# Final feed-forward: rows turned by transposing DMAs, two buffers for each stage, the second product three steps behind

**Profile.** How to read it: one execution, slowest core, us unless ns; L and a number is a source line. 1 busy time by engine, 2 the same in 40 slices (tenths; PEclk the granted TensorE clock), 3 DMA queues, 4 the chain that set the end, 5 groups by cost and what they waited for, 6 DMA issues and landing times.

```text
span 828.0 us, 8950 instructions
## 1 busy us (share of the span) xinstructions
PE 664.3 (80%) x2374; PEld 326.5 (39%) x2391; DVE 648.5 (78%) x817; ACT 316.1 (38%) x507; POOL 273.4 (33%) x221
## 2 busy tenths in 40 slices
PE   3105769989889988987967968869799937999996
PEld 2102333443334444443434534434355413445453
DVE  6999999999993232599899998898961129999993
ACT  4122323333223632332233332232232127877873
POOL 4443234353440730242432243223300066444210
PEclk9999989999999999997998879789799969999999
DMA  8636743433600435135124363451622052231111
GB/s 238 209 113 213 261 140 104 152 108 103 228 2 25 166 121 196 38 103 203 56 98 128 127 220 120 166 202 52 233 72 77 21 99 47 55 72 38 38 39 39
DMA packets 65871, 97.67 MB, mean 118 GB/s; under 512 B 7088, under 2 KB 23472, under 8 KB 65840
## 3 DMA queue, kind: packets, MB, share of 16 engines
q1 hardware_dynamic: 46656, 62.42, 22.4%
q10 hardware_dynamic: 15600, 26.49, 9.6%
q0 software_dynamic: 3584, 8.39, 4.7%
HBM read 72.38 MB, written 24.90 MB: 117 GB/s over the span
## 4 chain that ended last, share of the span: by engine, by line
DVE 45%; PE 32%; DMA 10%; issue 6%; ACT 3%; POOL 2%; ACTq 1%; DVEq 1%; POOLq 0%
PE bank L943 12%; DMA work<-slot_rows 8%; DVE den L1103 6%; PE bank L971 5%; DVE sc L1293 4%; DVE kk L1072 4%; PE bank L901 4%; DVE bwd_d L1088 3%; DVE bwd_n L1088 3%; DVE num L1087 3%; PE bank L834 3%; DVE den L1087 3%; PE bank L913 3%; PE bank L883 3%; DVE den L1092 2%
## 5 line engine op out<-in xcount | busy, mean ns | idle before, releaser
L943 PE MATMUL bank<-wexp,work 128*128 x368 | 179.9, 635 | 0.1
L486 POOL TENSOR_TENSOR den<-den,kk 128x512 f32<-128x512 f32 x32 | 43.8, 1367 | 307.2 <-DVE num L1095 307.2
L1103 DVE RECIPROCAL den<-den 128x512 f32<-128x512 f32 x32 | 107.3, 3353 | 1.1
L943 PEld LDWEIGHTS bank<-wexp,work 128*128 128x128 f32 x368 | 73.6, 206 | 85.7 <-issue 85.7
L566 ACT ACTIVATE kk<-kk 128x1024 f32<-128x1024 f32 x32 | 33.8, 1056 | 151.8 <-DVE kk L1072 151.8
L971 PE MATMUL bank<-wexp,heT 128*128 x184 | 82.8, 593 | 1.4 <-ACT xk L700 1.4
L1142 DVE SCALAR_TENSOR_TENSOR work<-work,bank 128x512 f32<-128x512 f32 x39 | 26.6, 683 | 67.5 <-ACT work L689 52.9
L913 PE MATMUL bank<-region,wexp 128*128 128x512 f32 x128 | 64.2, 648 | 11.1 <-DVE region L1181 11.1
L883 PE MATMUL bank<-region,wexp 128*128 128x512 f32 x128 | 62.0, 630 | 3.8 <-DVE work L1142 3.7
L1034 PE MATMUL bank<-region,wexp 128*128 128x512 bf16 x255 | 57.9, 379 | 8.3 <-ACT wexp L791 5.4
L901 PE MATMUL bank<-wexp,region 128*128 128x512 f32 x128 | 59.7, 610 | 3.5 <-DVE region L1181 3.1
(11 more groups left out here) (151 smaller groups left out, 1117.5 us busy)
## 6 DMA issues: line engine op xcount, KB each, us to landing
work<-in_L_ffn_w_dram SPq DMA_DIRECT2D x32, 256.0 KB, 3.9
wexp<-in_L_ffn_gate_w_dram SPq DMA_DIRECT2D x8, 1024.0 KB, 5.2
wexp<-in_L_ffn_up_w_dram SPq DMA_DIRECT2D x8, 1024.0 KB, 10.3
wexp<-in_L_ffn_down_w_dram SPq DMA_DIRECT2D x8, 1024.0 KB, 13.3
slot_rows<-work SPq DMA_DIRECT2D x24, 256.0 KB, 4.2
tx<-in_L_ffn_w_dram ACTq DMA_DIRECT2D x24, 256.0 KB, 3.6
work<-slot_rows ACTq DMA_DIRECT2D x23, 256.0 KB, 3.8
slot_out<-xk ACTq DMA_DIRECT2D x23, 256.0 KB, 2.0
```

Source lines behind the costliest of these rows:

```text
L943: last = mm(ps[:, :], xeT[:, p, k, :], wexp[:, bass.ds(at + (m_ * KC + k) * F, F)], start=k == 0, stop=k == KC - 1)
L1103: st.mark(v_.reciprocal(den[:, p], den[:, p]))
```

**Starting point.**

| quantity | before |
|---|---|
| time of three runs, us | 825.32 (824.76 to 827.15) |
| span of the profiled execution, us | 828.0 |
| mean granted TensorE clock, share of full | 0.934 |
| PE busy, us (share of span) | 664.3 (80%) |
| DVE busy | 648.5 (78%) |
| ACT busy | 316.1 (38%) |
| POOL busy | 273.4 (33%) |
| DMA moved | 97.67 MB, mean 118 GB/s |
| L1293, DVE, 32 times between 640 and 828 us | 37.7 us, mean 1,213 ns |
| L785, ACT, 32 times | 38.0 us, mean 1,234 ns |
| L778, ACT, 64 times | 38.7 us, mean 683 ns |

**Computes.**

```python
def _bitlinear(x, w):
    rms = rsqrt(max(mean(w * w), EPS))
    w_quant = clip(round(w * rms), -1.0, 1.0) / rms
    scale = 127.0 / max(max(abs(x), axis=-1, keepdims=True), EPS)
    x_quant = clip(round(x * scale), -128.0, 127.0) / scale
    return einsum('bsd,fd->bsf', x_quant, w_quant)
h = _bitlinear(x, w1)                # 512 -> 2048
h = gelu(h, approximate=False)
out = _bitlinear(h, w2)              # 2048 -> 512
...
x = x + out
```

**Modification.** The transposed rows come no longer from PE and PSUM (but for the first two tiles' input rows). SP issues a transposing DMA from one SBUF buffer to another, for the input row (128 x 512 bf16) and the hidden row (128 x 2048 bf16). The rounded hidden row, its transposed form and the second product's bank get two buffers. PE does the second product of tile t - 3 after the hidden product of tile t. ACT puts the two halves of the scaling of tile t - 1 between the gelus of tile t, and DVE orders its work anew. The loops over tiles are written out in full. Left out below: the semaphores' names, and parts of the old lists, which the functions above show.

```diff
         q1T = late(12, 1).bitcast(BF16).rearrange("p (a k t) -> p a k t", a=2, k=KC)
-        q2 = late(13, 2).bitcast(BF16)
-        q2T = late(15, 2).bitcast(BF16).rearrange("p (g t) -> p g t", g=KG)
-        fin = late(17, 2).rearrange("p (a c) -> p a c", a=2)
+        q2 = late(13, 4).bitcast(BF16).rearrange("p (a f) -> p a f", a=2)
+        q2T = late(17, 4).bitcast(BF16).rearrange("p (a g t) -> p a g t", a=2, g=KG)
+        fin = late(21, 2).rearrange("p (a c) -> p a c", a=2)
         HPS = bank[0:4]
-        QPS = bank[4][:, :].bitcast(BF16)
-        TPS = [bank[5][:, :].bitcast(BF16), bank[6][:, :].bitcast(BF16)]
-        OPS = bank[7]
+        OPS = bank[4:6]
+        QPS = bank[6][:, :].bitcast(BF16)
...
@@ -434,13 +432,34 @@
                     sp.dma_start(dst[:, j], src[e].rearrange("(k p) f -> p k f", p=P)).then_inc(s_wl, 16)
                 sp.wait_ge(s_wl, 48 * (e + 1))
 
-            with sp.Fori(0, NT // 2) as i:
-                for a in range(2):
-                    sp.wait_ge(s_fin, i * 2 + (a + 2))
-                    sp.dma_start(out_v[bass.ds(i * 2 + a, 1)].rearrange("o p c -> (o p) c"),
-                                 fin[:, a]).then_inc(s_store[a], 16)
+            def turn_1(t):
+
+                sp.wait_ge(s_q1, t + 1)
+                sp.wait_ge(s_hh, 4 * (t - 1))
+                sp.dma_start(q1T[:, t % 2], q1[:, t % 2], transpose=True).then_inc(s_q1T[t % 2], 16)
+
+            def turn_2(t):
+                sp.wait_ge(s_q2, 2 * t + 2)
+                if t >= 2:
+                    sp.wait_ge(s_out, t - 1)
+                sp.dma_start(q2T[:, t % 2], q2[:, t % 2], transpose=True).then_inc(s_q2T[t % 2], 16)
+
+            def store(t):
+                sp.wait_ge(s_fin, t + 1)
+                sp.dma_start(out_v[t], fin[:, t % 2]).then_inc(s_store[t % 2], 16)
+
+            for t in range(NT):
+                if t + 2 < NT:
+                    turn_1(t + 2)
+                if t >= 1:
+                    turn_2(t - 1)
+                if t >= 4:
+                    store(t - 4)
+            turn_2(NT - 1)
+            for t in range(NT - 4, NT):
+                store(t)
             for a in range(2):
-                sp.wait_ge(s_store[a], 16 * (NT // 2 + 1))
+                sp.wait_ge(s_store[a], 16 * NT // 2)
 
 
         @block.gpsimd
...
@@ -761,61 +780,49 @@
...
+            def tanh_1(t):
...
+            def gelu(t, j):
+                act.wait_ge(s_hh, 4 * t + j + 1)
+                if t >= 2 and j == 0:
+                    act.wait_ge(s_q2, 2 * t - 2)
+                a_(gel[:, t % 2, j * 512:(j + 1) * 512], HPS[j][:, :], ACT.Gelu,
+                   scale=sc[:, t % 2, 4:5]).then_inc(s_gelu, 1)
+
+            def scale_2(t, h):
+                a = t % 2
                 act.wait_ge(s_amax, t + 1)
-                for h in range(2):
-                    a_(gel[:, a, h * 1024:(h + 1) * 1024], gel[:, a, h * 1024:(h + 1) * 1024], ACT.Identity,
-                       scale=sc[:, a, 6:7], bias=magic[:, 0:1]).then_inc(s_rnd, 1)
-
...
+                a_(gel[:, a, h * 1024:(h + 1) * 1024], gel[:, a, h * 1024:(h + 1) * 1024], ACT.Identity,
+                   scale=sc[:, a, 6:7], bias=magic[:, 0:1]).then_inc(s_rnd, 1)
+
+            def q1T_copy(t):
+                act.wait_ge(s_q1tr, t + 1)
+                a_(q1T[:, t].rearrange("p k t -> p (k t)"), QPS[:, 0:512], ACT.Copy).then_inc(s_q1Ta, 1)
+
+            tanh_1(0)
+            tanh_1(1)
+            tanh_1(2)
+            q1T_copy(0)
+            tanh_1(3)
+            q1T_copy(1)
+            for t in range(NT + 1):
+                if t < NT:
+                    gelu(t, 0)
+                    gelu(t, 1)
+                if t >= 1:
+                    scale_2(t - 1, 0)
+                if t < NT:
+                    gelu(t, 2)
+                if t >= 1:
+                    scale_2(t - 1, 1)
+                if t < NT:
+                    gelu(t, 3)
+                if t + 4 < NT:
+                    tanh_1(t + 4)
 
 
         @block.tensor
...
@@ -1005,66 +1012,47 @@
                        s + 2 < NS, s == NS - 1, [w2_unit(3, 3)] if s == NT else units_late(s - 1))
 
 
-            def q1_tr(t, a):
+            def q1_tr(t):
                 pe.wait_ge(s_q1, t + 1)
-                pe.wait_ge(s_q1T, t + 1)
-                four(QPS, lambda q: q1[:, a, q * P:(q + 1) * P], identb[:], s_q1tr)
-
-            def hidden(t, a, j):
-                pe.wait_ge(s_q1T, t + 2)
-                pe.wait_ge(s_gelu, t * 4 + (j + 1))
+                if t:
+                    pe.wait_ge(s_q1Ta, t)
+                four(QPS, lambda q: q1[:, t, q * P:(q + 1) * P], identb[:], s_q1tr)
+
+            def hidden(t, j):
+                if t < 2:
+                    pe.wait_ge(s_q1Ta, t + 1)
+                else:
+                    pe.wait_ge(s_q1T[t % 2], 16 * (t // 2))
+                if t:
+                    pe.wait_ge(s_gelu, 4 * (t - 1) + j + 1)
                 for k in range(KC):
-                    last = mm(HPS[j][:, :], q1T[:, a, k, :], w1T[:, k, j * 512:(j + 1) * 512],
+                    last = mm(HPS[j][:, :], q1T[:, t % 2, k, :], w1T[:, k, j * 512:(j + 1) * 512],
                               start=k == 0, stop=k == KC - 1)
                 last.then_inc(s_hh, 1)
 
-            def q2_tr(t):
-                pe.wait_ge(s_q2, t * 2 + 6)
-                pe.wait_ge(s_q2Ta, t + 1)
-                pe.wait_ge(s_q2Tv, t + 1)
+            def result(t):
+                pe.wait_ge(s_q2T[t % 2], 16 * (t // 2 + 1))
+                if t >= 2:
+                    pe.wait_ge(s_fin, t - 1)
                 for g in range(KG):
-                    last = tr(TPS[g // 8][:, g % 8 * P:(g % 8 + 1) * P], q2[:, g * P:(g + 1) * P], identb[:])
-                last.then_inc(s_q2tr, 1)
-
-            def result(t):
-                pe.wait_ge(s_q2Ta, t + 2)
-                pe.wait_ge(s_q2Tv, t + 2)
-                pe.wait_ge(s_fin, t + 1)
-                for g in range(KG):
-                    last = mm(OPS[:, :], q2T[:, g, :], w2T[:, g, :], start=g == 0, stop=g == KG - 1)
+                    last = mm(OPS[t % 2][:, :], q2T[:, t % 2, g, :], w2T[:, g, :], start=g == 0, stop=g == KG - 1)
                 last.then_inc(s_out, 1)
 
             pe.wait_ge(s_wT, NU)
-            def step_1(t, a):
-                at = lambda m: not isinstance(t, int) or 0 <= t + m < NT
-                if at(1):
+            q1_tr(0)
+            q1_tr(1)
+            for t in range(NT + 3):
+                if t < NT:
                     for j in range(4):
-                        hidden(t + 1, 1 - a, j)
-                if at(2):
-                    q1_tr(t + 2, a)
-                if at(-1):
-                    result(t - 1)
-                if at(0):
-                    q2_tr(t)
-
-            q1_tr(0, 0)
-            step_1(-1, 1)
-            step_1(0, 0)
-            with pe.Fori(0, 5) as i:
-                for a in range(2):
-                    step_1(i * 2 + (a + 1), 1 - a)
-            for t in range(11, NT + 1):
-                step_1(t, t % 2)
+                        hidden(t, j)
+                if t >= 3:
+                    result(t - 3)
 
 
         @block.vector
         def _(dve):
             st = Steps(dve, s_vstep)
             v_ = nc.vector
...
@@ -1272,81 +1260,75 @@
...
+            def round_2(t, h):
+                a = t % 2
+                dve.wait_ge(s_rnd, 2 * t + h + 1)
+                if t >= 2:
+                    dve.wait_ge(s_q2T[a], 16 * (t // 2))
+                v_.tensor_scalar(q2[:, a, h * 1024:(h + 1) * 1024], gel[:, a, h * 1024:(h + 1) * 1024],
+                                 MAGIC, 127.0, ALU.subtract, ALU.min).then_inc(s_q2, 1)
+
...
+            for t in range(NT + 4):
+                if t + 2 < NT:
+                    round_1(t + 2)
+                if t < NT:
+                    largest(t, 0)
+                if 1 <= t <= NT:
+                    round_2(t - 1, 0)
+                if t >= 4:
+                    finish(t - 4)
+                if 1 <= t <= NT:
+                    round_2(t - 1, 1)
+                if t < NT:
+                    largest(t, 1)
+                    scale_of(t)
```

More of the change, by code:

```diff
@@ L261, in build @@
         s_q1tr = sem("s_q1tr")
-        s_q1T = sem("s_q1T")
+        s_q1T = [sem("s_q1T0"), sem("s_q1T1")]
+        s_q1Ta = sem("s_q1Ta")
         s_hh = sem("s_hh")
@@ L269, in build @@
         s_q2 = sem("s_q2")
-        s_q2tr = sem("s_q2tr")
-        s_q2Ta = sem("s_q2Ta")
-        s_q2Tv = sem("s_q2Tv")
+        s_q2T = [sem("s_q2T0"), sem("s_q2T1")]
         s_out = sem("s_out")
@@ L760, in _ @@
             o_copy(NS - 1, (NS - 1) % 2, (NS - 1) // 2)
-            def tanh_1(t, a):
+            def tanh_1(t):
                 act.wait_ge(s_x1, t + 1)
-                if not isinstance(t, int) or t >= 2:
+                if t >= 2:
                     act.wait_ge(s_y1, t - 1)
[L768 to L781, removed]
-                act.wait_ge(s_amax, t + 1)
```

(83 more changed lines are left out.)

**Forecast.** DVE was taken to set the pace, with PE close behind at 7.2 us a tile. From 825.3 us, 13 came off for the steps and 1.5 were added at the start, tail even: 814 us, 8 times in 10 between 803 and 845.

**Outcome.** Slower: a run takes 2.5% more time than it did.

The kernel after the change takes 847.69 us (median of four runs, 843.11 to 850.97), against 826.24 us for the kernel before (four runs, 824.76 to 829.25). The ratio is 1.025, with a 95% interval from 1.0215 to 1.0293: it became slower by about 21 us. The profiled execution took 847.39 us by its own time, with a span of 845.6 us.

The account below looks back on a forecast made before the run.

Parts of the forecast that it names:

- the pace of a step: DVE's work for one tile in the last stage: from 8.59 us to about 7.5, 13 us gained over some 13 steps.
- The copy's term: The copy L1318 comes off DVE: 0.68 us less a step, leaving 7.9 us.
- The rival named as strongest, a slow transposing DMA: Two transposing DMAs a step, 640 KB in one queue: 11 us a step, about 860 us; slower overall got 0.31.
- The contention with GpSimd: L1296 on DVE takes 1.00 us while GpSimd multiplies, 0.17 after; half of the 0.83 us counted as saved.
- The start: Before the first gelu, ACT must do the fourth tile's tanh, which waits for a gather: about 1.5 us lost.
- The tail: After the last reduction, 13.3 us before: a second product drops out, a 512 KB transposing DMA of 6 us enters; about even.

**Why the prediction was wrong.**

**The main cause.** The kernel is 21 us slower because the rewrite closed a loop of waits between VectorE and ScalarE. DVE's scaling and rounding of the input row of tile t + 2 was moved to the head of its step. In it stands a wait for all four gelus of tile t, because the scale that they read is overwritten there. ACT's third and fourth gelu of tile t were at the same time put behind the two halves of the scaling of tile t - 1, which wait for DVE's last result of the step before. So ACT runs scaling, gelu, scaling, gelu while DVE, after 1.1 us of work, stands idle for 2.69 us: in 13 steps 35.0 us, and 36.9 us with a wait of 2.00 us in the first tile. With a separate scale column for each tile, and thus without the wait, the kernel took 811.66 us instead of 847.69; with the gelus in a row and the wait left in, 816.02 us. Either edit alone turns the change from 2.5% slower to 1.7% and 1.2% faster than before.

**The step that failed: the pace of a step.** The prediction took the old step of 8.59 us, where DVE was busy nearly all the time, subtracted the copy that DVE loses (0.68 us) and part of an overlap with GpSimd, and gave 7.5 us. That was a sum of DVE's work, and as such it was near: with the loop opened by a scale column for each tile, a step takes 7.80 us while GpSimd works. The copy's term came out exactly: once GpSimd has finished, a step is 7.57 us before and 6.90 us with the loop open. But the forecast carried over from the old order that DVE finds every input ready; it put DVE's wait for ScalarE at nothing, without a reason. The same wait for the gelus stood in the old code too, and cost nothing: there the group came after the reduction of that tile's long row, which needs all four gelus anyhow, and ACT did its four gelus in a row. The new order of both lists was in the diff, and following one wait through both would have shown the loop: after DVE's last result come at least 1.24 + 0.67 + 1.23 + 0.67 = 3.8 us of ACT, with 1.1 us of DVE's work beside them, 2.7 us of idle time. Measured: 10.5 us a step while GpSimd works. Over the 15 steps between the first tile's row scale and the last one's, the average was 8.37 us before, 9.62 us after, and 7.09 us with the loop open.

That the forecast of 814 us lies so near the 811.66 us of the opened kernel is in part luck. The opened kernel's steps gained 19.2 us where 13 were forecast, and its start and end gave back 3.3 us where 1.5 were.

**The rival named as strongest, a slow transposing DMA, was the wrong one.** It gave about 860 us, not far from the measured time, but by a mechanism that is not there. With plain copies of the same bytes, which leave the rows untransposed, the kernel took 850.98 us and its 15 steps took 144.3 us, the same as with the transposes; and at 7.80 us a step the queue carries both transposes and the store. The direction was missed although 0.31 was given to slower, and the measured time lies 3 us above the range of 803 to 845 us.

**The contention with GpSimd was half right.** In the old order L1296, the small instruction that takes the larger of the two halves' largest values, took 0.83 us longer while GpSimd multiplied, and the forecast took half of that as saved. This instruction did come free (0.16 us instead of a median of 0.99), but the block went to other instructions: the rounding of the input row took 1.40 us instead of 0.43 in the steps with GpSimd at work, and with a scale column for each tile the second rounding of the long row took 1.58 instead of 0.68 us. There nothing of it was saved. With the gelus in a row about half was: the same rounding took 1.10 us, and a step 7.30 us with GpSimd at work and 6.89 us without. How much is lost hangs on which instructions meet. The Trainium skill, in SBUF — State Buffer, section "Who interferes with whom", says that DVE and GpSimd share one pair of ports, which whoever comes first holds for its whole instruction, and that a `tensor_scalar` can need it while a `tensor_reduce` on this chip never does. The trace agrees: the roundings (both are TENSOR_SCALAR) stretch next to GpSimd, and the reduction of 1,024 columns stays at 1.2 us, with GpSimd at work or not.

**The start was undercounted, and for another reason.** The forecast gave 1.5 us for the early tanh of the fourth tile. From the issue of the last expert output's store to the first tile's row scale it took 25.0 us instead of 20.0. The chain of waits after the change shows why (start us, us, what; the store was issued at 658.39 us):

```profile
671.77 0.51 DVE wexp L1278
672.32 0.61 PE bank L841 x4
672.92 0.22 issue
673.14 5.12 PE bank L1029 x15
...
678.29 0.70 ACT wexp L793
...
679.21 1.42 DVE wexp L1273
680.66 0.43 DVE wexp L1278
681.08 2.27 DVE sc L1283 x2
```

The fourth tile's tanh is not in it. PE now transposes the second tile's input row (L841) before the first hidden product (L1029), and for that waits for DVE's rounding of this row: the first hidden product starts 14.75 us after the store's issue instead of 13.02. The first tile's last gelu ends 20.6 us after it instead of 18.7, 1.9 us later. The other 3.1 us come from DVE's scaling and rounding of the third tile's row, which now stand before the first tile's two reductions, so that both reductions come after the last gelu; before the change only the second did. The scaling took 1.41 us, beside GpSimd, where it takes 0.48 us alone. The 1.5 us of the forecast were near the 1.9 us by luck, and these 3.1 us it lacked. The same stretch took 24.9 us with a scale column for each tile, so it does not belong to the loop.

**The tail was about right.** The tail is the time from the last tile's row scale to the end. "About even" was forecast, with 6 us for the exposed transpose of 512 KB. The tail grew by 1.1 us, from 16.8 to 17.9, and the chain of waits after the change shows the transpose with 5.38 us (start us, us, what):

```profile
831.64 5.38 DMA wexp<-wexp
837.07 1.89 PE bank L1038 x4
838.96 0.22 issue
839.18 3.17 PE bank L1038 x11
842.37 0.75 DVE wexp L1307
```

What the forecast lacked is that PE, which had stood idle for 2.30 us before the last product, did it at about two thirds of its usual pace: 5.3 us instead of 3.6. In its first four matmuls the granted clock was 0.50, the level of 1.2 GHz, and four took 1.89 us, 0.47 us each, where 16 in a row at 1.00 take 3.6 us, 0.23 us each. With the gelus in a row PE stood idle for 2.25 us there and the last product took 5.3 us again; with a scale column for each tile it stood idle for 1.20 us, and the product took 3.6 us at a granted clock of 1.00. With plain copies there was no gap between the last two products, and the tail was 13.9 us.

**What to carry to other kernels.**

When the order of two engines' lists is changed, take every wait in the moved group, find the instruction that satisfies it, and look where that one stands in the other engine's new list. If it stands there behind an instruction that itself waits for the first engine, each step has idle time that no sum of busy times contains. A wait that only protects a scratch value of one column with two buffers can be bought off with a few bytes, here 64 a partition for 36 us. And idle time in front of a tiny instruction, here 36.9 us with a loss of 21, names the cause faster than the shares of busy time do.

**What the runs showed of the hardware.**

- A transposing DMA from SBUF to SBUF took a median of 2.4 us from issue to landing for 128 x 512 bf16 and 4.9 us for 128 x 2048 (4.2 at least, 8.5 at most); plain copies of the same bytes took 1.9 and 3.4 us. With the loop opened by a scale column for each tile the medians of the transposes were 4.0 and 4.3 us. The DMA share between 700 and 780 us was 0.60 with the transposes and 0.36 with the plain copies, at the same 102 GB/s. The Trainium skill, in Advanced Engine Details and Errata, section "X-Bar Transpose (TRN2)", calls transposing DMAs as fast as regular ones. Here they were not: 0.5 to 1.5 us longer, and with over half as much again of the DMA engines' time. The last stage had 41,360 DMA packets of under 512 B with the transposes and 976 with the plain copies.
- The transposes of one tile and its store fit into a step of 7.80 us at a DMA share of 0.70, and with the gelus in a row into one of 7.30 us at 0.71, so this queue did not set the step.
- The granted TensorE clock was 1.00 between 700 and 780 us in the kernel before and with the loop opened, and 0.89 where PE waited in every step (PE busy 60.7 us of 80 instead of 75.8 before and 75.7 with a scale column for each tile). The second product's matmuls averaged 430 ns over the last stage with the loop closed, and 379 before and with that column; these are durations of single records, which overlap, so 16 in a row take less than 16 of them.
- Profiles of kernels that are equal in all stages up to the last began that stage between 658.4 and 667.6 us. What sets this was not found; it is why stages were compared here and not only spans.
